# A program of its own for the work behind the last step of a recurrence

**Trace summary.** One profiled execution on the slowest core, in us unless ns is written; L12 is line 12 of the kernel. 1 busy time (PEld: TensorE's weight loads), 2 busy tenths in 40 slices (PEclk: granted clock), 3 DMA queues, 4 the chain that ended last, 5 costly groups with the idle time before them and its releaser, 6 DMA issues. The chain is left out here.

```text
span 556.4 us, 20404 instructions
## 1 busy us (share of the span) xinstructions
PE 534.8 (96%) x6521; PEld 446.2 (80%) x6521; DVE 420.4 (76%) x2791; ACT 424.4 (76%) x2190; POOL 81.4 (15%) x232
## 2 busy tenths in 40 slices
PE   6999879999999999999999999999999999999986
PEld 4455425668898898999999989999999899989875
DVE  3456565887788888888888888888888888888852
ACT  3225555668888888888888888888888888888853
POOL 2010000011111111111111111111111111111111
PEclk9555555999999999999999999999999999999989
DMA  8100000000000000000000000000000000000000
GB/s 227 28 2 1 0 1 1 4 2 2 3 8 4 8 2 8 2 8 2 8 2 8 3 7 4 8 2 8 2 8 2 9 2 7 4 6 4 6 2 11
DMA packets 7514, 5.89 MB, mean 11 GB/s; under 512 B 1216, under 2 KB 6896, under 8 KB 7408
## 3 DMA queue, kind: packets, MB, share of 16 engines
q1 hardware_dynamic: 6784, 4.57, 3.0%
q10 hardware_dynamic: 528, 0.03, 0.1%
q0 software_dynamic: 96, 0.00, 0.0%
HBM read 3.55 MB, written 1.05 MB: 8 GB/s over the span
## 5 line engine op out<-in xcount | busy, mean ns | idle before, releaser
L970 DVE TENSOR_TENSOR_SCAN CC<-th,DE 128x16 f32<-128x16 f32 x510 | 115.5, 226 | 1.0 <-issue 1.0
L768 PE MATMUL bank<-f,hid 128*128 128x128 f32 x512 | 114.0, 304 | 0.9 <-ACT hid L472 0.6
L527 ACT ACTIVATE GF<-Z,cst 64x32 f32<-64x32 f32 x255 | 105.3, 413 | 7.4 <-ACT Z L508 0.4
L731 PE MATMUL bank<-GF,cst 128*128 128x32 f32 x510 | 104.6, 288 | 0.3
L734 PE MATMUL bank<-Tf,vrep_ws 128*128 128x32 f32 x510 | 104.2, 287 | 0.0
L472 ACT ACTIVATE hid<-bank,b1T 128x128 f32<-128x128 f32 x256 | 95.0, 372 | 7.8 <-PE bank L666 7.0
L666 PE MATMUL bank<-xnT,f1p 128*128 128x128 f16 x1024 | 99.2, 219 | 0.6 <-ACT hid L472 0.6
L743 PE MATMUL bank<-hp,w2p 128*128 128x384 f16 (+1 forms) x299 | 93.4, 337 | 0.0
L731 PEld LDWEIGHTS bank<-GF,cst 128*128 128x128 f32 x510 | 76.7, 190 | 16.9 <-ACT GF L527 0.5
L666 PEld LDWEIGHTS bank<-xnT,f1p 128*128 128x128 f16 x1024 | 78.3, 97 | 10.6 <-ACT hid L472 0.8
L768 PEld LDWEIGHTS bank<-f,hid 128*128 128x128 f32 x512 | 78.1, 193 | 2.4 <-issue 1.8
(11 more groups left out here) (148 smaller groups left out, 994.5 us busy)
## 6 DMA issues: line engine op xcount, KB each, us to landing
x_tok<-in_x_dram SPq DMA_DIRECT2D x4, 256.0 KB, 4.3
f<-in_L_ffn_W_dram SPq DMA_DIRECT2D x1, 1024.0 KB
out_dram<-acc SPq DMA_DIRECT2D x16, 64.0 KB
w<-in_L_attn_W_dram SPq DMA_DIRECT2D x3, 64.0 KB, 4.0
cst<-shape_constants_dram SPq DMA_DIRECT2D x1, 148.5 KB, 2.4
wfg<-in_L_conv_Wf_dram ACTq DMA_DIRECT2D x1, 8.0 KB, 2.6
wfg<-in_L_conv_Wg_dram ACTq DMA_DIRECT2D x1, 8.0 KB, 3.0
bhc<-in_L_conv_bh_dram POOLq DMA_DIRECT2D x1, 0.1 KB, 3.3
```

The lines of the kernel that those rows point to most:

```text
L527: act.activation(GF[p][0:NODES, :], Z[p][:, :], ACT.Tanh, bias=half_nodes, scale=half_nodes).then_inc(f_ready, 1)
L731: pe.matmul(psS[p][:, 0:W4], fold_w, GF[1 - p][:, :], start=False, stop=False)
L768: mm = pe.matmul(psO[e % 2][:, 0:D], hid[u % 2][:, :], f2[:, u, :], start=(half == 0), stop=(half == HH - 1))
L970: return dve.tensor_tensor_scan(flat[0], flat[1], flat[2], 0.0, ALU.mult, ALU.add)
```

**Timings so far.**

- time, median of 3: 555.17 us (552.11 to 556.45)
- profiled execution: 558.15 us, its span 556.4 us
- PE busy, DVE busy, ACT busy, POOL busy: 534.8, 420.4, 424.4, 81.4 us
- last matmul of the recurrence's last step: about 532.6 us
- PE busy, 522 to 530 us, granted clock 1.00: 8.00 of 8.00 us
- PE busy, 530 to 538 us, granted clock 0.98: 5.86 of 8.00 us
- PE busy, 538 to 546 us, granted clock 0.80: 6.79 of 8.00 us
- PE busy, 546 to 551 us, granted clock 1.00: 4.85 of 5.00 us
- last addition to acc ends, last store follows: 553.81 us

**Computes.**

```python
# x after the convolutional attention of the first layer: t is (8, 256, 128)
t = t + _L1_attn_ref(_ln_t(t), v, W1, W2, W3)        # lax.scan over 256 steps
t = t + _L1_ffn_ref(_ln_t(t), Wr, br, W1, b1, W2, b2)

def _L1_ffn_ref(x, Wr, br, W1, b1, W2, b2):
    logits = xf @ Wr.T + br
    probs = softmax(logits)
    top2_prob, top2_idx = jax.lax.top_k(probs, 2)
    comb = zeros((n, 8)).at[arange(n)[:, None], top2_idx].add(top2_prob)
    h = gelu(einsum('nd,edh->enh', xf, W1) + b1[:, None, :])   # hidden 256
    o = einsum('enh,ehd->end', h, W2) + b2[:, None, :]
    return einsum('ne,end->nd', comb, o)
```

**Patch.** The two last calls of the step program are replaced by a function tail() on each engine; GpSimd's calls the same tile function as before for the last tile. The 23 units left (7 of tile 14, 16 of tile 15) rotate over three banks for the upward product (psA[0], psA[1], psH) and three tiles hidt for the gelu. The downward product of a unit is issued two units after its upward product. The outputs of tile 15 rotate over four banks (psO and psS). The matmuls for the layernorm, the router and the bias are issued at other places among the units, and VectorE's router operations follow each other with no additions to acc between them. In the last step of the recurrence the two products for a step that doesn't exist are left out.

```diff
--- before.py
+++ after.py
@@ -206,17 +206,13 @@
         comb = pair("comb", [P, P])
         combT = sb("combT", [P, P])
         hid = pair("hid", [P, P])
+        hidt = [sb(f"hidt{i}", [P, P]) for i in range(3)]
 
         psA = bank[0:2]
         psS = bank[2:4]
         psH = bank[4]
         psO = bank[5:7]
         psT = bank[7]
-
-        def hidden(k, u):
-
-            return (psA if k >= TILES and u % 2 else [psH] * 2)[0][:, 0:P]
-
 
         ld_cst, ld_w, ld_attn, ld_bias, ld_ffn = (sem(n) for n in ("ld_cst", "ld_w", "ld_attn", "ld_bias", "ld_ffn"))
         ld_x = [sem(f"ld_x{g}") for g in range(4)]
@@ -280,11 +276,24 @@
         def in5(ap):
             return ap.rearrange("p (w b) -> p w b", b=B)
 
-        def over_tiles(eng, tile):
+        def over_tiles(tile, tail):
             for k in range(TILES):
                 tile(k, TS * k, TS, True)
-            tile(TILES, TS * TILES, TS, False)
-            tile(TILES + 1, TS * (TILES + 1), ACC_LAG, False)
+            tail()
+
+
+        PREV, LAST = TS * (TILES - 2), TS * (TILES - 1)
+        LAST_PAR = (TILES - 1) % 2
+        DONE = TS * TILES
+        OPEN = TS - LEAD
+        tail_units = [(PREV, u) for u in range(OPEN, UNITS)] + [(LAST, u) for u in range(UNITS)]
+        FRESH = UNITS - OPEN
+        tail_hidden = [psA[0], psA[1], psH]
+        tail_out = [psO[0], psO[1], psS[0], psS[1]]
+
+        def out_bank(jb, e):
+
+            return tail_out[e % 4] if jb == LAST else psO[e % 2]
 
         def experts_step(k, base, i, last):
 
@@ -390,7 +399,10 @@
                     pool.wait_ge(prob_done, jb + TS)
                     pool.tensor_scalar(comb[par][:, 0:E], rprob[:, :], ers[:, 0:1], None, ALU.mult).then_inc(comb_done, TS)
 
-            over_tiles(pool, tile)
+            def tail():
+                tile(TILES, DONE, TS, False)
+
+            over_tiles(tile, tail)
 
         @block.scalar
         def _(act):
@@ -467,9 +479,9 @@
                 act.activation(Tp[0][p][:, :], psA[p][:, 0:W5], ACT.Tanh, scale=1 / WS).then_inc(t1_ready, 1)
 
 
-            def gelu_of_unit(k, jp, jb, u):
+            def gelu_of_unit(jb, u):
                 act.wait_ge(up_ps, jb + u + 1)
-                act.activation(hid[u % 2][:, :], hidden(k, u), ACT.Gelu, bias=b1T[:, u:u + 1], scale=1 / WS
+                act.activation(hid[u % 2][:, :], psH[:, 0:P], ACT.Gelu, bias=b1T[:, u:u + 1], scale=1 / WS
                                ).then_inc(gelu_done, 1)
 
             act.wait_ge(projected, 1)
@@ -489,8 +501,8 @@
                         act.wait_ge(projected, n + 1)
                         tanh_of_item(p)
                     before = experts_step(k, base, i - 1, False)[1] if i else experts_step(k - 1, base - TS, TS - 1, False)[1]
-                    if before and (chain or (k == TILES and i == 0)):
-                        gelu_of_unit(k - 1 if i == 0 else k, *before)
+                    if before:
+                        gelu_of_unit(*before[1:])
                     if early:
                         par, jb = early
                         if i == 8:
@@ -519,14 +531,37 @@
                     if early and i == 8:
                         act.wait_ge(ul_done, jb + TS)
                         act.activation(rl[:, :], ul[:, :], ACT.Identity, bias=1.0, scale=-1.0).then_inc(rl_done, TS)
-                    if unit and not chain:
-                        gelu_of_unit(k, *unit)
                     if chain and not first:
                         act.wait_ge(z_ready, n + 1)
                         act.wait_ge(g_ready, n + 1)
                         act.activation(GF[p][0:NODES, :], Z[p][:, :], ACT.Tanh, bias=half_nodes, scale=half_nodes).then_inc(f_ready, 1)
 
-            over_tiles(act, tile)
+            def tail():
+                def gelu(t):
+                    jb, u = tail_units[t]
+                    act.wait_ge(up_ps, jb + u + 1)
+                    act.activation(hidt[t % 3][:, :], tail_hidden[t % 3][:, 0:P], ACT.Gelu, bias=b1T[:, u:u + 1], scale=1 / WS
+                                   ).then_inc(gelu_done, 1)
+
+                gelu_of_unit(PREV, OPEN - 1)
+                for t in range(3):
+                    gelu(t)
+                act.wait_ge(stats, DONE)
+                act.wait_ge(stored, LAST)
+                act.copy(acc[LAST_PAR][:, :], psT[:, 0:P]).then_inc(copied, TS)
+                for t in range(3, FRESH):
+                    gelu(t)
+                act.wait_ge(xn_ps, DONE)
+                act.copy(xnT[0][LAST_PAR][:, :], psT[:, 0:P]).then_inc(xnT_done, TS)
+                for t in range(FRESH, len(tail_units)):
+                    gelu(t)
+                    if t == FRESH + 1:
+                        act.wait_ge(dl_done, DONE)
+                        act.activation(ul[:, :], dl[:, :], ACT.Tanh, scale=0.5).then_inc(ul_done, TS)
+                        act.wait_ge(ul_done, DONE)
+                        act.activation(rl[:, :], ul[:, :], ACT.Identity, bias=1.0, scale=-1.0).then_inc(rl_done, TS)
+
+            over_tiles(tile, tail)
 
         @block.tensor
         def _(pe):
@@ -717,7 +752,7 @@
 
                         pe.wait_ge(r2_ready, n)
                         product(in5(psA[p][:, 0:W5]), w3w, relu, False, True, SECOND_PART).then_inc(projected, 1)
-                    if chain:
+                    if chain and n < S - 1:
 
                         if first:
 
@@ -744,11 +779,8 @@
 
                     _, before, _ = (experts_step(k, base, i - 1, k > TILES) if i else
                                     experts_step(k - 1, base - TS, TS - 1, k - 1 > TILES))
-                    if before and not (k >= TILES and unit):
+                    if before:
                         pe.wait_ge(gelu_done, before[1] + before[2] + 1)
-                    elif before:
-
-                        pe.wait_ge(gelu_done, before[1] + before[2] + (1 if k == TILES and i == 0 else 0))
                     if unit:
                         jp, jb, u = unit
                         if not before:
@@ -756,7 +788,7 @@
                                 pe.wait_ge(f1_lo, UNITS)
                             else:
                                 pe.wait_ge(gelu_done, jb + u)
-                        product(hidden(k, u), [f1p[m][:, u * P:(u + 1) * P] for m in range(2)],
+                        product(psH[:, 0:P], [f1p[m][:, u * P:(u + 1) * P] for m in range(2)],
                                 [xnT[m][jp][:, :] for m in range(2)], True, True, ALL_PRODUCTS).then_inc(up_ps, 1)
                     if before:
                         jp, jb, u = before
@@ -772,7 +804,52 @@
                     if early:
                         early_work(i, *early)
 
-            over_tiles(pe, tile)
+            def tail():
+                def up(t):
+                    jb, u = tail_units[t]
+                    pe.wait_ge(gelu_done, jb + u - 2)
+                    product(tail_hidden[t % 3][:, 0:P], [f1p[m][:, u * P:(u + 1) * P] for m in range(2)],
+                            [xnT[m][(jb // TS) % 2][:, :] for m in range(2)], True, True, ALL_PRODUCTS).then_inc(up_ps, 1)
+
+                def down_from(data, jb, u):
+                    e, half = u // HH, u % HH
+                    pe.wait_ge(gelu_done, jb + u + 1)
+                    if half == 0:
+                        if jb == LAST and 2 <= e < 4:
+                            pe.wait_ge(th_rest_ready, S - 1)
+                            pe.wait_ge(g_ready, S)
+                        else:
+                            pe.wait_ge(acc_done, jb + 2 * (e - (4 if jb == LAST and e >= 4 else 2)) + 2)
+                    mm = pe.matmul(out_bank(jb, e)[:, 0:D], data[:, :], f2[:, u, :], start=(half == 0), stop=(half == HH - 1))
+                    if half == HH - 1:
+                        mm.then_inc(down_ps, 2)
+
+                def down(t):
+                    down_from(hidt[t % 3], *tail_units[t])
+
+                up(0)
+                down_from(hid[(OPEN - 1) % 2], PREV, OPEN - 1)
+                up(1)
+                early_work(0, LAST_PAR, LAST)
+                for t in range(2, FRESH):
+                    up(t)
+                    down(t - 2)
+                early_work(2, LAST_PAR, LAST)
+                down(FRESH - 2)
+                down(FRESH - 1)
+                early_work(5, LAST_PAR, LAST)
+                n = len(tail_units)
+                for t in range(FRESH, n + 2):
+                    if t < n:
+                        up(t)
+                    if t - 2 >= FRESH:
+                        down(t - 2)
+                    if t == FRESH + 11:
+                        early_work(11, LAST_PAR, LAST)
+                    if t == FRESH + 13:
+                        early_work(13, LAST_PAR, LAST)
+
+            over_tiles(tile, tail)
 
         @block.vector
         def _(dve):
@@ -960,7 +1037,7 @@
                 if i == B2_STEP:
                     dve.wait_ge(b2_ps, n)
 
-                    dve.wait_ge(acc_done, jb + 2 * ((i - ACC_LAG + 1) // 2))
```

(29 more changed lines are left out.)

**Outcome.** The edit saved 1.0% of the run time.

The kernel after takes 549.44 us in the median of 17 runs (544.66 to 556.04), the kernel before 555.17 us (549.26 to 560.54, also 17 runs). The ratio is 0.990, with a 95% interval of 0.9869 to 0.9931: the change makes the kernel 1.0% faster. Without the slow runs, those over 1.5% above the fastest of the same kernel (5 of 17 before, 8 of 17 after), the medians are 553.64 and 548.50 us, 5.1 us apart.

The account below looks back on a forecast made before the run. Tile 15's serial layernorm bounds the tail's front; then routing weights and the remaining units set the end. The last addition comes 5.6 us earlier: 555.2 - 5.6 = 549.6, plus 0.2 for unseen waits, likeliest 549.8 us, range 547.3 to 552.5.

Parts of the forecast that it names:

- four banks: Tail, tile 15: four output banks carry experts 0 to 3; TensorE then waits 0.8 us for a bank at expert 4.
- no hesitating downward product: Tail units in full flow: 0.50 us in place of 0.62, since a 0.46 us downward product waiting for its gelu disappears.
- a count of what is left when a bank comes free for the fifth expert: From 543.8 us: seven downward products (2.0), five upward (1.1), two small matmuls (0.4), last downward (0.47), ending at 547.75.
- logits issued right behind the layernorm: Router of tile 15: logits follow the transposed layernorm at once, starting at about 538.75 us, 1.6 us earlier.
- the clock would stay near full speed: Tail: tile 14's units fill the wait, TensorE is hardly idle, and the granted clock stays near 1.0.
- The way to a slower kernel that it named: Tail: hand-over stalls halve the clock, 16 units take 0.95 us each, ending about 557 us; slower by over 1%: 0.05.
- VectorE without additions: Logits to first weighted addition: 0.5 us off the 5.17 us, so that addition starts at about 543.4 us.
- the fifth expert's first downward product: Tail, tile 15: TensorE reaches expert 4 at about 543.0 us and waits 0.8 us for a bank.
- allowed for 0.2: Whole kernel: 0.2 us added to 549.6 us for waits not seen.
- the sum promised 5.6 us: End of the tail: last addition starts at about 547.8 us instead of 553.46, 5.6 us earlier, with the store unchanged.

**Why the prediction was right, and where it was off.**

**The main cause.** The tail is the work behind the recurrence: the layernorm and the router of the last tile, a serial chain, and beside it 23 units of an upward product, a gelu and a downward product each. The router ends in the routing weights, and only with them can VectorE empty the output banks of the last tile, by adding each expert's output to the result acc (the weighted additions). Before, two output banks and a transpose that needs the weights, issued behind the fourth downward product of the last tile, stopped TensorE for 1.09 us until the weights came. Twelve of the sixteen downward and eleven of the sixteen upward products were still to do then, at 0.62 us a unit: 7.96 us from the first to the last weighted addition. In the new program eight downward products are done when TensorE first waits for the weights, about half the work is left, and each unit takes 0.50 us: 4.62 us. This is 3.3 of the 4.9 us by which the stretch from the end of the recurrence to the last addition shrinks (20.22 to 15.33 us). With two output banks put back the stretch grew by 4.4 us, with the transpose put back to its early place alone by 3.3 us, with the downward products one unit behind the upward ones instead of two by 1.6 us. The prediction had this mechanism: four banks, no hesitating downward product, and a count of what is left when a bank comes free for the fifth expert.

**The parts need each other.** With the router's logits issued later the stretch grew by 1.6 us as well, and the four figures add up to 10.9 us, more than twice the gain. About 1.6 us in each of the first two is the granted clock, which fell to half behind the longer waits that these kernels have (2.17 and 1.84 us); the old kernel's wait of 1.09 us for the weights had full speed behind it. Even without these shares the figures come to 7.6 us. Four banks with a later transpose in the old program gave 1.5 us, once the clock's share is set aside, because TensorE reached that point late: it saves the wait but can't get ahead. The later place of the transpose without the banks, or the banks without the later place, stop it at the same unit.

**The router, 1.8 us.** This is the second part of what the prediction counted on: logits issued right behind the layernorm, and router operations with no additions to acc between them. From the start of VectorE's operation that finishes the transposed layernorm to the first weighted addition it is 5.70 us now and was 7.49 us. The router sets the end one to one: with the logits moved 1.6 us later, the last addition came 1.6 us later, while the work behind it took the same 4.6 us. For VectorE without additions the prediction took 0.5 us off, and the way from the logits to the first weighted addition did become 0.60 us shorter (5.17 to 4.57). The trace bears out the reason in part. Of the 0.60 us, 0.26 lie where an addition to acc stood before, between VectorE's subtraction of the maximum from the logits and its search for the index of that maximum (0.47 and now 0.21 us from start to start). The other 0.36 lie ahead of the subtraction (0.90 and now 0.54 us from the operation that finishes the logits), where no addition stood before either, and their cause is open. From the index on the way through GpSimd to the first weighted addition is 3.8 us in both.

**The clock, up to 0.9 of those 1.8 us.** The prediction said that the clock would stay near full speed, and the granted clock is 1.00 in every window from 530 to 549 us. The way to a slower kernel that it named, half speed for all sixteen units, did not come; its own terms, 15.2 us from 538.6 us on, end at 553.8 us, where the old kernel's last addition ended, and so would not have made it slower either. In all three traces of the kernel before, TensorE stood 1.27 us for the layernorm, and the granted clock was then 0.50 for 3 us, that is 1.2 GHz. With this wait filled by unused matmuls the clock stayed at 1.00 and the stretch was 19.35 us. The Trainium skill, "TensorE: Matmul & The Clock Gate", section "What's actually happening", knows only these two levels, and the rows agree: means such as 0.62 stand in windows that hold some of both. It ties the lower level to an array that has been idle. The traces bear that out in part: half speed followed waits of 1.27, 1.84 and 2.17 us in three kernels. But full speed followed the same wait of 1.27 us in one trace of the old program with four banks, waits of 0.93 to 1.29 us for the routing weights in four traces of old programs, and one of 1.61 us in the new program with late logits. So the length of the wait alone doesn't decide, and what does is open. That page calls the watching free-running, not tied to the kernel's start, which would allow it; no run here shows it.

**Steps that were mis-sized.** I gave 0.45 us from the end of VectorE's operation that finishes the transposed layernorm to the router's first VectorE operation; it took 0.84 us, because that operation starts 0.47 us after the last recorded logits matmul, where 0.11 us was measured before. The layernorm itself, which I left unchanged, is 0.24 us longer. From router to first weighted addition I said 4.65 us and it took 4.57; from there to the last addition 4.4, and it took 4.62. I let TensorE reach the fifth expert's first downward product at 543.0 us and wait 0.8 us for a bank; it came there at about 544.2 us and waited 0.17 us. That did not move the end, since the bank came free later still, but bank and engine now come at nearly the same time. The last addition came at 548.48 us instead of 547.8, and of the 0.7 us in between I had allowed for 0.2. So the sum promised 5.6 us from the tail and the tail gave 4.9.

**Why the median hit all the same.** That it hit within 0.4 us is in part luck. The forecast was 549.8 us and the median is 549.44. The medians of all 17 executions differ by 5.7 us, the tails by 4.9; the other 0.8 us is within what the part ahead of the tail varies. In the 17 times of the new kernel the next one above 549.44 is 553.19 us, so one long execution more in place of a short one would have moved the median by 3.8 us. A gain of 1.0% is at the edge of what this kernel's times can show (interval 0.7 to 1.3%), the tail in the trace shows it without doubt.

**The step of the lag.** Before its run I took 0.12 us a unit for the downward product that waits for its gelu, and so 0.7 us for about six units. Issued one unit late instead of two, the downward products cost 1.56 us. The price of a unit was right (0.62 us in the mean against 0.50); but the waits also slow the units ahead of the routing weights, so that nine downward products are left behind them instead of eight, and the layernorm's end comes 0.27 us later.

**What to carry to other kernels.**

In a tail with a serial chain (here normalise and route) and a pile of independent work, ask how much of the pile can be done before the chain's result is needed, and count the instructions left behind it. The limit is the earliest of several: output buffers, the place of the first instruction in program order that needs the result, and how far the engine has come by then; lifting one alone gives only the wait in front of it. Issue the chain's own operations at once, since each delay of theirs goes straight into the end. Compare a stretch of the trace with fixed marks when the rest of the kernel varies by more than the effect. And when a part is taken back to price it, look for what the longer wait brings with it, here half speed, before its cost is called the part's worth.

**What the runs showed of the hardware.**

- A wait of TensorE costs twice: it restarts with a downward product of 0.46 us instead of 0.28, and if the clock falls the units behind it run at half speed, 0.95 instead of 0.50 us each. With the transpose that needs the routing weights issued early, the stretch grew by 3.3 us, and the distances between the units put about 1.6 us of that down to the clock.
- A wait of 1.27 us was followed by half speed in three traces of the old kernel and one of 1.61 us by full speed in a form of the new one. What decides is open.
- Four chained matmuls of 128 fp16 columns take 0.22 us at full clock in the chain. The Trainium skill, "TensorE: Matmul & The Clock Gate", section "Wait — 56ns, not 53.3ns?", gives 55.6 ns from start to start at 128 columns, and the trace agrees (0.22 / 4 = 0.055 us).
- The Trainium skill, "Perfetto Trace Analysis", section "Matmuls", advises rotating independent groups through different PSUM banks. The runs agree with 4.4 us for two banks less in the new program, 1.6 us of it by the clock, and add a condition: with four banks but the transpose of the routing weights issued six units earlier, 3.3 us were lost.
- Between the logits' last matmul record and the VectorE operation that reads them lie 0.11 us in all five traces of the old program and its variants and 0.46 to 0.47 us in all six of the new one and its variants. Ends of matmuls are modelled, and why the gap differs wasn't settled.
- The first 100 us decide how long an execution of this kernel takes: with a mean granted clock of 0.75 between 30 and 100 us the tail began at 528.94 us, with 0.50 at 535.76 us. Clock and time go together in the five traces of the unchanged kernels; what sets that clock was not tested.
